# Paired attention heads in two column halves: float32 value products, row totals summed on VectorE

## The chip, the cores and the metric

The kernel runs on one core of one Trainium2 chip as a single program. The metric is the device time of one execution in microseconds (us); lower is better. The core has five engines that run their own instruction streams and meet at semaphores: TensorE (PE in the profile; its weight loads are listed apart as PEld), VectorE (DVE), ScalarE (ACT), GpSimd (POOL) and SyncE (SP), which here only issues DMAs.

## The reference, cut to what matters

The reference is four layers over `x` of shape (2, 1024, 256); each adds a gated attention and a gated feed-forward part to `x`. The change touches two of the four attentions, the one of layer 1 (L1a: 4 heads, RMS-normalised queries and keys, a mask over the context) and the one of layer 3 (L3a: 16 heads). Both do the same thing in each head of 64 columns, over 1024 tokens plus 154 context rows as keys:

```python
dots = jnp.einsum('bhid,bhjd->bhij', q, k) * scale        # 1024 queries x 1178 keys
attn = jax.nn.softmax(dots, axis=-1)
out  = jnp.einsum('bhij,bhjd->bhid', attn, v)
out  = out.transpose(0, 2, 1, 3).reshape(b, n, h * d)
return out @ Wo + bo
```

## The kernel before

Both attentions are built from one class, `Attention`, and one set of functions. The work is cut into **units**: one pair of heads of one batch. L3a has 16 units (8 pairs, 2 batches), L1a has 4. A unit is 40 **slots**. A slot takes one head `h` of the pair, one block `b` of 512 queries and one chunk `c` of up to 128 keys (10 chunks: eight of 128, then 78 and 76), in the order block, head, chunk: `b, h, c = n // 20, (n // 10) % 2, n % 10`. So ten slots in a row, a **group**, finish one head of one block.

What a slot does:

- `multiply_keys` (lines 2000 and 2001): two fp32r products on TensorE put the scores, keys by queries, into one of two banks (`st_bank`). The second carries the low parts and, in 8 extra rows, the query's largest score with a minus sign.
- `attention_act` (2046, 2047): ScalarE takes the exponential from the bank. In L3a it does so twice, once rounded to fp32r (`pt_hi`) and once in float32 (`pt`); in L1a once (`pt`).
- `attention_dve` (2157), L3a only: VectorE subtracts, `pt_lo = pt - pt_hi`.
- `multiply_values` (1987): the product with the values, added up over the ten chunks of a group in one bank, `o_bank`. The stationary operand is the values of one head with a 65th column of ones, so row 65 of the result is the softmax's denominator. In L3a these are three fp32r products (high x high, low x high, high x low), in L1a one float32 product, which the trace records as two weight loads and two matmuls.

`multiply_values` runs 4 slots (L3a) or 2 slots (L1a) behind `multiply_keys`. L1a issues two slots together (keys, keys, side work, values, values), L3a one at a time.

**Side work** lies between them on TensorE at slots set by `side_slots`: projections of the next unit's queries, keys and values (L3a: q0 to v4), the output product of the unit before (o0 to o7, one tile of 128 tokens each), the transposes of the maxima (nA, nB). It uses two `side` banks in turn, each freed by ScalarE or VectorE. Sixteen times in a unit, at every second slot from 8 on, `scores_pe` (1934) computes 128 x 1178 scores of the next unit into three banks, and `largest` (2127) on VectorE reduces them to the row maxima; the next `scores_pe` waits for that (`maxed`).

**End of a group**: ScalarE copies `o_bank` (`keep_group`, 2061); SP moves row 65 to 128 partitions (`move_totals`), VectorE inverts it (`invert_group`), SP writes it to DRAM and reads it back spread over 64 partitions, and GpSimd multiplies (`scale_group`, 2192) into `out_t`, from which o0 to o7 read.

All waits are counted semaphores written out by hand, so the order of work on each engine is the order of the code.

Of the kernel before, what the change touches and what calls it, by code (L numbers as in the profile page):

```python
# [1772 lines left out]
class Attention:  # L1773
# [4 lines left out]
    def __init__(self, nc, sb, psum, sem, projected, gate, split=False, out_t=None):  # L1778
        self.gate, self.split = gate, split
        self.lag = 4 if split else 2  # L1780
        self.slots_together = 1 if split else 2
        self.pt_slots = 5 if split else 4
        self.exp_slots = 4
        self.prepares = 8 if split else 7
# [4 lines left out]
        self.v = sb("v", [P, 2, KEY_CHUNKS, 2, HEAD + 1], F32R if split else F32)  # L1789
        self.pt = sb("pt", [P, 4, BLOCK])  # L1790
        if split:
            self.v_lo = sb("v_lo", [P, 2, KEY_CHUNKS, 2, HEAD + 1], F32R)
            self.pt_hi, self.pt_lo = sb("pt_hi", [P, self.pt_slots, BLOCK], F32R), sb("pt_lo", [P, self.pt_slots, BLOCK], F32R)
            self.v_kept, self.lo_made = sem("v_kept"), sem("lo_made")
# [3 lines left out]
        self.totals = sb("totals", [P, BLOCK // P])  # L1798
        self.inverse = nc.dram_tensor("l3a_inverse" if projected else "l1a_inverse", [1, BLOCK], F32, kind="Internal").ap()
        self.diagonal, self.last_totals = sb("diagonal", [P, BLOCK]), sb("last_totals", [P, BLOCK // P])  # L1800
        self.shared = sb("shared", [HEAD, 2, BLOCK])
# [9 lines left out]
        self.pv_done, self.o_kept, self.moved = sem("pv_done"), sem("o_kept"), sem("moved")  # L1811
# [3 lines left out]
        self.passed_pe, self.last_inverted, self.diagonal_made = sem("passed_pe"), sem("last_inverted"), sem("diagonal_made")  # L1815
        self.parts = Q_PARTS + V_PARTS if projected else ()
        self.first_order = list(self.parts + ("nA",))
        self.order = list(("nB",) + self.parts + FIRST_OUT + ("nA",) + LAST_OUT)
        self.order_of_first = list(self.parts[0:6] + ("nB",) + self.parts[6:] + FIRST_OUT + ("nA",) + LAST_OUT)
# [34 lines left out]
def attention_prepare(pool, chip, a):  # L1854

    ones = lambda ap: pool.memset(ap.bitcast(F32), 1.0).then_inc(a.prepared, 1)
    zeros = lambda ap: pool.memset(ap.bitcast(F32), 0.0).then_inc(a.prepared, 1)
    ones(a.k2[HEAD:HEAD + 8, :, 0, :])
    zeros(a.k2[0:HEAD, :, 1, :])
    zeros(a.q2[0:HEAD, :, 1, :])  # L1860
    pool.wait_ge(a.prepared, 2)
    ones(a.k2[0:8, :, 1, :])
    ones(a.v[:, :, :, :, HEAD:HEAD + 1])
    if a.split:
        zeros(a.v_lo[:, :, :, :, HEAD:HEAD + 1])
    zeros(a.out_t[:, 1, :])
    pool.tensor_scalar(a.minus[:], chip.ident[0:8, 0:8], -1.0, None, ALU.mult).then_inc(a.prepared, 1)
# [7 lines left out]
def number(unit, g):  # L1875

    return unit * GROUPS + (g + 1)


def side_pe(pe, chip, a, uses, name, unit, u, project):  # L1880
# [5 lines left out]
    if name[0] == "n":  # L1886
        h = "AB".index(name[1])
        pe.wait_ge(a.maxed, uses.maxima + (8 if h == 0 else 0))
        ins = pe.transpose(bank[0:8, 0:P], a.maxima[:, h * 8:h * 8 + 8], chip.ident[:])
    elif name == "tr":  # L1890
        pe.wait_ge(a.o_kept, number(unit, GROUPS - 1) + 1)
        for n in range(BLOCK // P):
            ins = pe.matmul(bank[:, n:n + 1], a.out[HEAD:HEAD + 1, 1, n * P:(n + 1) * P], chip.ones[HEAD:HEAD + 1, 0:1], start=True, stop=True)
    elif name == "ts":
        pe.wait_ge(a.diagonal_made, 1)
        ins = pe.matmul(bank[:], chip.ones[:], a.diagonal[:], start=True, stop=True)
    elif name[0] == "o":
        t = int(name[1])
        if t == 0:
            pe.wait_ge(a.ot_done, number(unit, -3) + 3)  # L1900
            project.w_out_ready(pe, unit, u)
        if t == 4:
            pe.wait_ge(a.ot_done, number(unit, -1) + 3)
        ins = pe.matmul(bank[:, 0:D], a.out_t[:, 1 - u, t * P:(t + 1) * P], project.w_out(unit), start=True, stop=True)
    elif name[0] == "e":
        t = int(name[1])
        if t % 4 == 0:
            pe.wait_ge(a.ot_done, number(unit, 1 if t == 0 else 2) + 3)
            if t == 4:
                pe.wait_ge(a.side_read[uses.bank("ts")], uses.read_with("ts"))  # L1910
            project.w_out_ready(pe, unit + 1, 1 - u)
        ins = pe.matmul(bank[:, 0:D], a.out_t[:, u, t * P:(t + 1) * P], project.w_out(unit + 1), start=True, stop=True)
# [5 lines left out]
def scores_pe(pe, a, unit, u, n, mask, uses, project):  # L1918

    h, t = n // 8, n % 8  # L1920
    banks = a.s_bank if unit is not None else a.first_banks[n % 2]
    if n == 0:
# [3 lines left out]
    if unit is not None:  # L1926
        pe.wait_ge(a.maxed, unit * 16 + n)
    elif n >= 2:
        pe.wait_ge(a.maxed, n - 1)
# [10 lines left out]
def score_slot(n):  # L1940

    return 8 + 2 * n
# [5 lines left out]
def side_slots(projected, first):  # L1948

    at = {}  # L1950
    at["nB"] = 8 if first else 1
    if projected:
        for j, name in enumerate(Q_PARTS + V_PARTS):
            at[name] = 2 + j + (first and j >= 6)
    for j, name in enumerate(FIRST_OUT):
        at[name] = 14 + 2 * j
    at["nA"] = 25
    for j, name in enumerate(LAST_OUT):
        at[name] = 28 + 2 * j
    for j, name in enumerate(OWN_FIRST):  # L1960
        at[name] = 36 + j
# [3 lines left out]
def attention_pe(pe, chip, a, unit, u, uses, project, mask=None, following=True):  # L1965
# [9 lines left out]
    def multiply_values(unit, u, n):  # L1975
        b, h, c = n // 20, (n // 10) % 2, n % 10
        row, rows = key_chunk(c)
        if a.split:
            pe.wait_ge(a.lo_made, unit * SLOTS_OF_UNIT + (n + 1 + a.exp_slots))
        else:  # L1980
            pe.wait_ge(a.exped, unit * SLOTS_OF_UNIT + (n + 1 + 2))
        if c == 0:
            pe.wait_ge(a.o_kept, number(unit, n // 10))
        slot = n % a.pt_slots
        parts = ((a.v, a.pt_hi), (a.v_lo, a.pt_hi), (a.v, a.pt_lo)) if a.split else ((a.v, a.pt),)
        for k, (v, pt) in enumerate(parts):
            ins = pe.matmul(a.o_bank[0:HEAD + 1, :], v[0:rows, u, c, h, :], pt[0:rows, slot, :],  # L1987
                            start=c == 0 and k == 0, stop=c == KEY_CHUNKS - 1 and k == len(parts) - 1)
        ins.then_inc(a.pv_done, 1)

    def multiply_keys(n):
        b, h, c = n // 20, (n // 10) % 2, n % 10
        row, rows = key_chunk(c)
        if n == 10:
# [9 lines left out]
    def side_work(n):  # L2004
        for name, slot in slots.items():
            if slot == n and name in uses.names:

                side_pe(pe, chip, a, uses, name, unit, u if name[0] in "oe" else 1 - u, project)
# [7 lines left out]
    for at in range(0, SLOTS_OF_UNIT, a.slots_together):  # L2016
        together = range(at, at + a.slots_together)
        for n in together:
            multiply_keys(n)
        for n in together:  # L2020
            side_work(n)
        for n in together:
            if n >= a.lag:
                multiply_values(unit, u, n - a.lag)
            elif not is_first(unit):
                multiply_values(unit - 1, 1 - u, SLOTS_OF_UNIT + n - a.lag)
    if not following:
        for n in range(SLOTS_OF_UNIT - a.lag, SLOTS_OF_UNIT):
            multiply_values(unit, u, n)


def attention_act(act, a, unit, u, uses, scale, project, mask=None, following=True):
    slots = side_slots(bool(a.parts), is_first(unit))
    for n in range(SLOTS_OF_UNIT):
        b, h, c = n // 20, (n // 10) % 2, n % 10
        row, rows = key_chunk(c)
        act.wait_ge(a.pv_done, unit * SLOTS_OF_UNIT + (n + 1))
        act.wait_ge(a.st_done, unit * SLOTS_OF_UNIT + (n + 1))
        if n % 10 == a.lag and n > 10:
            keep_group(act, a, unit, n // 10 - 1)  # L2040
        if n == a.lag and not is_first(unit):
            keep_group(act, a, unit - 1, GROUPS - 1)
        bias = mask.columns[0:rows, u * 2 + c - 8:u * 2 + c - 7] if mask is not None and c >= 8 else 0.0
        if a.split:
            act.wait_ge(a.lo_made, unit * SLOTS_OF_UNIT + (n + 1))
            act.activation(a.pt_hi[0:rows, n % a.pt_slots, :], a.st_bank[0:rows, n % 2, :], ACT.Exp, bias=bias, scale=scale)  # L2046
        act.activation(a.pt[0:rows, n % 4, :], a.st_bank[0:rows, n % 2, :], ACT.Exp, bias=bias, scale=scale).then_inc(a.exped, 1)  # L2047
        if following:
            for name, slot in slots.items():
                if slot == n and name in uses.names:  # L2050
# [3 lines left out]
    if not following:  # L2054
        keep_group(act, a, unit, GROUPS - 1)


def keep_group(act, a, unit, g):
# [1210 lines left out]
```

## Time and profile before

| what | us |
|---|---|
| time, median of 3 runs | 3154.49 |
| lowest and highest | 3149.79, 3155.48 |
| span of the profiled execution | 3153.9 |
| exponentials of L1a, first to last start | 430.9 to 707.8 |
| exponentials of L3a, first to last start | 1615.7 to 2760.7 |

The span is the time from the first to the last instruction of one profiled execution; that execution has no other time of its own. A row of a timeline gives start and duration of an instruction; matmuls overlap their successors, so the distance from start to start, not the duration, is what one costs TensorE. The granted clock is a share of full speed: 1.00 is 2.4 GHz and 0.50 is 1.2 GHz.

### The profile page before, as it was taken

The numbers are of one execution on the slowest core, as the hardware profiler recorded it, in microseconds if no ns is written. First come the engines' busy times: TensorE is split into PE (matmuls) and PEld (weight loads), VectorE is DVE, ScalarE is ACT, GpSimd is POOL, SyncE is SP. The second block draws the span as 40 slices with busy tenths as digits, with TensorE's granted clock in tenths as the row PEclk, the third lists the DMA queues.
The fourth block names the chain that finished last, engine by engine and source line by source line (L and its number), as shares of the span: only waits on it lengthen the run. The fifth ranks groups of instructions, "written<-read, shape, count | busy, mean of one in ns | idle before, by whom it ended". The sixth has DMA issues, their size and how long they took to land. (4 is left out here: it accounts for less than half of the span.)

```text
span 3153.9 us, 46493 instructions
## 1 busy us (share of the span) xinstructions
PE 2847.3 (90%) x14008; PEld 2140.0 (68%) x14009; DVE 1901.6 (60%) x3606; ACT 1430.5 (45%) x2987; POOL 581.9 (18%) x653
## 2 busy tenths in 40 slices
PE   6796869996998889999779999999999999979997
PEld 4696545555887678999647767666666777646665
DVE  4413555526555444344568888888888888764443
ACT  1232544431211114444347777677677777821111
POOL 0132110001443110000100000000000000006776
PEclk8698879995999789999889999999999999979999
DMA  1343011002322011000011111111111011024655
GB/s 41 104 143 120 1 33 22 24 9 94 105 91 97 16 33 36 14 27 0 11 29 32 27 28 30 24 30 24 34 31 32 22 32 24 11 69 133 162 145 122
DMA packets 152524, 162.28 MB, mean 51 GB/s; under 512 B 41234, under 2 KB 121974, under 8 KB 152118
## 3 DMA queue, kind: packets, MB, share of 16 engines
q1 hardware_dynamic: 114678, 102.40, 12.1%
q0 software_dynamic: 21280, 34.11, 4.7%
q10 hardware_dynamic: 16416, 24.12, 2.3%
q8 instruction: 51, 0.84, 0.1%
q14 instruction: 99, 0.81, 0.1%
HBM read 114.16 MB, written 27.51 MB: 45 GB/s over the span
## 5 line engine op out<-in xcount | busy, mean ns | idle before, releaser
L2046 ACT ACTIVATE l3a_pt_hi<-l3a_banks 128x512 fp32r<-128x512 f32 (+2 forms) x640 | 382.3, 597 | 302.1 <-PE l3a_banks L1987 249.2
L2157 DVE TENSOR_TENSOR l3a_pt_lo<-l3a_pt,l3a_pt_hi 128x512 fp32r<-128x512 f32 (+2 forms) x640 | 469.1, 741 | 65.2 <-ACT l3a_pt L2047 60.5
L2047 ACT ACTIVATE l3a_pt<-l3a_banks 128x512 f32<-128x512 f32 (+2 forms) x640 | 378.1, 591 | 0.0
L2127 DVE TENSOR_REDUCE l3a_maxima<-l3a_banks 128x1 f32<-128x1178 f32 x256 | 351.1, 1374 | 3.5 <-PE l3a_banks L1934 3.3
L1987 PE MATMUL l3a_banks<-l3a_pt_hi,l3a_v 128*65 128x512 f32 (+2 forms) x640 | 287.1, 449 | 5.6 <-DVE l3a_pt_lo L2157 3.2
L2192 POOL TENSOR_TENSOR l3a_out_t<-l3a_out,l3a_shared 64x512 f32<-64x512 f32 x64 | 86.6, 1353 | 1092.1 <-DMA l3a_shared<-l3a_inverse 1092.1
L2000 PE MATMUL l3a_banks<-l3a_q,l3a_k 128*128 128x512 f32 (+2 forms) x640 | 253.6, 396 | 9.8 <-ACT l3a_pt L2047 8.3
L2001 PE MATMUL l3a_banks<-l3a_q,l3a_k 72*128 72x512 f32 (+5 forms) x640 | 253.0, 395 | 0.0
L1987 PE MATMUL l3a_banks<-l3a_pt_hi,l3a_v_lo 128*65 128x512 f32 (+2 forms) x640 | 252.2, 394 | 0.0
L1987 PE MATMUL l3a_banks<-l3a_pt_lo,l3a_v 128*65 128x512 f32 (+2 forms) x640 | 252.1, 394 | 0.0
L1934 PE MATMUL l3a_banks<-l3a_k,l3a_q 128*128 128x512 f32 (+1 forms) x768 | 208.3, 380 | 7.4 <-DVE l3a_maxima L2127 7.4
L1934 PEld LDWEIGHTS l3a_banks<-l3a_k,l3a_q 128*128 128x128 f32 x768 | 142.1, 191 | 41.6 <-DVE l3a_maxima L2127 14.1
L2000 PEld LDWEIGHTS l3a_banks<-l3a_q,l3a_k 128*128 128x128 f32 (+2 forms) x640 | 115.5, 180 | 73.4 <-ACT l3a_pt L2047 10.7
L1610 ACT ACTIVATE l2f_hidden_hi<-l2f_p_h,l2f_b_pair 128x512 fp32r<-128x512 f32 x128 | 89.3, 697 | 150.3 <-PE l2f_p_h L1563 140.0
L2941 POOL DMA_INDIRECT out_dram<-l3f_y_rows,l3f_token_index x96 | 147.8, 1539 | 40.9 <-issue 28.2
L1662 DVE TENSOR_TENSOR l2f_hidden_lo<-l2f_hidden,l2f_hidden_hi 128x512 fp32r<-128x512 f32 x128 | 88.6, 692 | 107.6 <-ACT l2f_hidden L1611 107.6
L1987 PE MATMUL l1a_banks<-l1a_pt,l1a_v 128*65 128x512 f32 (+2 forms) x320 | 151.6, 596 | 1.7 <-ACT l1a_out L2061 1.7
L1002 PE MATMUL l1f_p_h<-l1f_xt_tile,l1f_w 128*128 128x128 f32 x1184 | 142.3, 279 | 7.1 <-issue 6.1
L1002 PEld LDWEIGHTS l1f_p_h<-l1f_xt_tile,l1f_w 128*128 128x128 f32 x1184 | 138.0, 195 | 14.5 <-issue 14.1
L3037 PE MATMUL l3f_p_h<-l3f_xt,l3f_w 128*128 128x320 f32 x512 | 144.8, 436 | 1.2 <-DVE l3f_xt L3199 1.2
L1577 PE MATMUL l2f_p_y<-l2f_w_hi,l2f_hidden_lo 128*128 128x256 f32 x512 | 144.7, 283 | 0.0
L1577 PE MATMUL l2f_p_y<-l2f_w_hi,l2f_hidden_hi 128*128 128x256 f32 x512 | 144.6, 282 | 0.0
(597 smaller groups left out, 5891.8 us busy)
## 6 DMA issues: line engine op xcount, KB each, us to landing
l3f_w<-in_L_ffn_w SPq DMA_DIRECT2D x96, 256.0 KB, 3.6
l0f_w<-in_L_ffn_W ACTq DMA_DIRECT2D x12, 1024.0 KB, 6.7
l1f_w<-in_L_ffn_W ACTq DMA_DIRECT2D x18, 512.0 KB, 4.7
l2f_w<-in_L_ffn_w SPq DMA_DIRECT2D x16, 512.0 KB, 4.6
l3a_q<-l3a_q SPq DMA_DIRECT2D x64, 128.0 KB, 2.3
l3a_k<-l3a_k SPq DMA_DIRECT2D x64, 128.0 KB, 2.3
l3a_shared<-l3a_inverse SPq DMA_DIRECT2D x64, 128.0 KB, 3.2
l0f_w<-in_L_ffn_W SPq DMA_DIRECT2D x4, 1024.0 KB, 7.5
```

Source lines behind the costliest of these rows:

```text
L1002: ins = pe.matmul(p_h[:, bank, (f % 2) * P:(f % 2 + 1) * P], w[:, u, c, f * P:(f + 1) * P], xt_tile[:, c * P:(c + 1) * P], start=c == 0, s ...
L1577: ins = pe.matmul(p_y[:, bank, half * D:(half + 1) * D], h[:, n % 2, f, j * P:(j + 1) * P], a[:, u, 1, f * D:(f + 1) * D], start=f == 0 an ...
L1934: ins = pe.matmul(banks[:, c, 0:end - at], lhs, a.k1[:, u, h, at:end], start=True, stop=not masked)
L1987: ins = pe.matmul(a.o_bank[0:HEAD + 1, :], v[0:rows, u, c, h, :], pt[0:rows, slot, :], start=c == 0 and k == 0, stop=c == KEY_CHUNKS - 1 a ...
L2000: pe.matmul(a.st_bank[0:rows, n % 2, :], a.k1[:, u, h, row:row + rows], a.q1[:, u, h, queries], start=True, stop=False)
L2001: pe.matmul(a.st_bank[0:rows, n % 2, :], a.k2[second, u, h, row:row + rows], a.q2[second, u, h, queries], start=False, stop=True).then_inc ...
L2046: act.activation(a.pt_hi[0:rows, n % a.pt_slots, :], a.st_bank[0:rows, n % 2, :], ACT.Exp, bias=bias, scale=scale)
L2047: act.activation(a.pt[0:rows, n % 4, :], a.st_bank[0:rows, n % 2, :], ACT.Exp, bias=bias, scale=scale).then_inc(a.exped, 1)
L2127: dve.tensor_reduce(a.maxima[:, n:n + 1], banks.rearrange("p a b -> p (a b)")[:, 0:KEYS], AX.X, ALU.max).then_inc(a.maxed, 1)
L2157: dve.tensor_tensor(a.pt_lo[0:rows, slot, :], a.pt[0:rows, n % 4, :], a.pt_hi[0:rows, slot, :].bitcast(F32), ALU.subtract).then_inc(a.lo_m ...
L2941: pool.indirect_dma_start(sums, bass.IndirectOffsetOnAxis(token_index[0:n, u, j:j + 1], 0), y_rows[0:n, u, j, :], None, bounds_check=TOKEN ...
L3037: ins = pe.matmul(p_h[:, k + f, 0:CAP], w[:, u, c, f * P:(f + 1) * P], xt[:, c, u * CAP:(u + 1) * CAP], start=c == 0, stop=c == DC - 1)
```

## The change

In both attentions:

- **Slots in another order.** A slot is now block, chunk, head: `slot_of(n)` gives `n // 20, n % 2, n % 20 // 2`. The two heads of a pair take the same chunk one after the other, and 20 slots finish a block for both heads. Both attentions issue two slots together and run the values two slots behind the keys.
- **Value products.** `multiply_values` issues, for a pair of slots, two float32 products with 64 stationary columns each: head 0 into partitions 0 to 63 of `o_bank`, head 1 into partitions 64 to 127. L3a's `pt_hi`, `pt_lo`, `v_lo` and the second exponential are gone, as is the 65th column.
- **Totals.** VectorE adds each pair's exponentials (128 x 1024) to `sums`, for nine of the ten chunks of a block; for the first chunk ScalarE takes the exponential a second time, straight into `sums`. Once per block, new side work (t0, t1; tr at the end) adds up over the partitions: eight float32 products, each with 128 columns of `sums`, read with a step of four, as stationary operand and one column of ones as moving operand.
- **End of a block** in place of the end of a group: one copy of all 128 rows, one inversion, one write to DRAM, two reads (64 partitions each), one multiplication of 128 x 512 on GpSimd. The DMA that moved row 65 is gone.
- **Outputs** by two tiles at a time: one VectorE addition of 128 x 512 in place of two of 128 x 256 (o0 to o3 in place of o0 to o7).
- L3a keeps four pairs of exponentials (`pairs_kept=4`), L1a two. Some slots of side work move.

```diff
+def slot_of(n):
+    return n // SLOTS_OF_BLOCK, n % 2, n % SLOTS_OF_BLOCK // 2
...
+def totals_pe(pe, chip, a, bank, b):
+    for h in range(2):
+        columns = a.sums[:, b, h, :].rearrange("p (q n) -> p n q", n=BLOCK // P)
+        for n in range(BLOCK // P):
+            at = h * (BLOCK // P) + n
+            ins = pe.matmul(bank[:, at:at + 1], columns[:, n, :], chip.ones[:, 0:1], start=True, stop=True)
+    return ins
...
-    def multiply_values(unit, u, n):
-        b, h, c = n // 20, (n // 10) % 2, n % 10
+    def multiply_values(unit, u, first):
+        b, _, c = slot_of(first)
         row, rows = key_chunk(c)
-        if a.split:
-            pe.wait_ge(a.lo_made, unit * SLOTS_OF_UNIT + (n + 1 + a.exp_slots))
-        else:
-            pe.wait_ge(a.exped, unit * SLOTS_OF_UNIT + (n + 1 + 2))
+        pe.wait_ge(a.exped, unit * SLOTS_OF_UNIT + (first + 2 + 2))
         if c == 0:
-            pe.wait_ge(a.o_kept, number(unit, n // 10))
-        slot = n % a.pt_slots
-        parts = ((a.v, a.pt_hi), (a.v_lo, a.pt_hi), (a.v, a.pt_lo)) if a.split else ((a.v, a.pt),)
-        for k, (v, pt) in enumerate(parts):
-            ins = pe.matmul(a.o_bank[0:HEAD + 1, :], v[0:rows, u, c, h, :], pt[0:rows, slot, :],
-                            start=c == 0 and k == 0, stop=c == KEY_CHUNKS - 1 and k == len(parts) - 1)
-        ins.then_inc(a.pv_done, 1)
+            pe.wait_ge(a.o_kept, number(unit, b))
+        for h in range(2):
+            pe.matmul(a.o_bank[h * HEAD:(h + 1) * HEAD, :], a.v[0:rows, u, c, h, :], a.pt[0:rows, (first + h) % a.pt_slots, :],
+                      start=c == 0, stop=c == KEY_CHUNKS - 1).then_inc(a.pv_done, 1)
...
-        if a.split:
-            act.wait_ge(a.lo_made, unit * SLOTS_OF_UNIT + (n + 1))
-            act.activation(a.pt_hi[0:rows, n % a.pt_slots, :], a.st_bank[0:rows, n % 2, :], ACT.Exp, bias=bias, scale=scale)
-        act.activation(a.pt[0:rows, n % 4, :], a.st_bank[0:rows, n % 2, :], ACT.Exp, bias=bias, scale=scale).then_inc(a.exped, 1)
+        if c == 0:
+            act.activation(a.sums[0:rows, b, h, :], a.st_bank[0:rows, n % 2, :], ACT.Exp, bias=bias, scale=scale)
+        act.activation(a.pt[0:rows, n % a.pt_slots, :], a.st_bank[0:rows, n % 2, :], ACT.Exp, bias=bias, scale=scale).then_inc(a.exped, 1)
...
-        if a.split:
-            slot, rows = n % a.pt_slots, key_chunk(n % 10)[1]
+        b, h, c = slot_of(n)
+        if h == 1 and c > 0:
+            rows, slot = key_chunk(c)[1], (n - 1) % a.pt_slots
+            total = a.sums[0:rows, b, :, :].rearrange("p h q -> p (h q)")
+            dve.wait_ge(a.summed, number(unit, b - 1) * SUMS_OF_BLOCK + (c - 1 + a.pairs_kept))
             dve.wait_ge(a.exped, unit * SLOTS_OF_UNIT + (n + 1 + 2))
-            dve.tensor_tensor(a.pt_lo[0:rows, slot, :], a.pt[0:rows, n % 4, :], a.pt_hi[0:rows, slot, :].bitcast(F32),
-                              ALU.subtract).then_inc(a.lo_made, 1)
+            dve.tensor_tensor(total, total, a.pt[0:rows, slot:slot + 2, :].rearrange("p h q -> p (h q)"), ALU.add).then_inc(a.summed, 1)
```

## Rows read from the trace of the kernel before

**Rows 1.** Windows, one unit of L1a, one of L3a: us, busy (instructions) PE PEld DVE ACT POOL, clock.

```profile
500.00:567.00 67.00, 65.48 (x233) 36.52 (x232) 34.12 (x39) 30.17 (x57) 5.07 (x4) 1.00 0.12 26
...
1687.00:1758.00 71.00, 70.94 (x327) 49.79 (x326) 62.68 (x92) 51.96 (x104) 5.29 (x4) 1.00 0.12 27
```

**Rows 2.** Waits inside one unit of L3a (1687 to 1758): us, times, longest.

```profile
PEld l3a_banks L1987 <- ACT l3a_out L2061: 0.6, 2, 0.3
...
PEld l3a_banks L1934 <- DVE l3a_maxima L2127: 0.4, 1, 0.4
```

**Rows 3.** Groups by line, values: count, busy us, mean ns of one, idle before.

```profile
L1987 PE MATMUL l3a_banks<-l3a_pt_hi,l3a_v 128*65 128x512 f32 (+2 forms) x640 | 287.1, 449 | 5.6 <-DVE l3a_pt_lo L2157 3.2 <-ACT l3a_out L2061 2.1
...
L1987 PE MATMUL l1a_banks<-l1a_pt,l1a_v 128*65 128x512 f32 (+2 forms) x320 | 151.6, 596 | 1.7 <-ACT l1a_out L2061 1.7
```

**Rows 4.** Timeline of TensorE in L3a: a slot, then a transpose with 8 stationary columns.

```profile
2202.43 0.39 PE L2000 MATMUL l3a_banks<-l3a_q,l3a_k 128*128 128x512 f32 x1
...
2202.89 0.39 PE L1987 MATMUL l3a_banks<-l3a_pt_hi,l3a_v 128*65 128x512 f32 x1
...
2203.59 0.39 PE L2000 MATMUL l3a_banks<-l3a_q,l3a_k 128*128 128x512 f32 x1
2203.82 0.39 PE L2001 MATMUL l3a_banks<-l3a_q,l3a_k 72*128 72x512 f32 x1
2204.05 0.27 PE L1889 MATMUL l3a_side<-chip_ident,l3a_maxima 128*8 128x128 f32 x1
2204.08 0.47 PE L1987 MATMUL l3a_banks<-l3a_pt_hi,l3a_v 128*65 128x512 f32 x1
2204.39 0.39 PE L1987 MATMUL l3a_banks<-l3a_pt_hi,l3a_v_lo 128*65 128x512 f32 x1
```

**Rows 5.** Timeline of TensorE in L1a: scores, mask product, two slots' values, keys.

```profile
601.17 0.71 PE L1934 MATMUL l1a_banks<-l1a_k,l1a_q 128*128 128x512 f32 x3
601.72 0.27 PE L1936 MATMUL l1a_banks<-l1a_mask_row,l1a_mask_ones 128*128 128x154 f32 x1
601.83 1.88 PE L1987 MATMUL l1a_banks<-l1a_pt,l1a_v 128*65 128x512 f32 x4
603.14 0.80 PE L2000 MATMUL l1a_banks<-l1a_q,l1a_k 128*128 128x512 f32 x1
603.78 0.40 PE L2001 MATMUL l1a_banks<-l1a_q,l1a_k 128*128 128x512 f32 x1
```

**Rows 6.** Timeline of TensorE in layer 2's attention: float32 products, some with one stationary row.

```profile
1074.84 0.69 PE L1241 MATMUL l2a_pb<-l2a_keys,chip_xt 128*128 128x154 f32 x4
1075.46 0.52 PE L1242 MATMUL l2a_pb<-l2a_column_term,chip_ones 1*128 1x154 f32 x2
1075.91 0.79 PE L1241 MATMUL l2a_pb<-l2a_keys,chip_xt 128*128 128x154 f32 x4
1076.64 0.52 PE L1242 MATMUL l2a_pb<-l2a_column_term,chip_ones 1*128 1x154 f32 x2
```

**Rows 7.** Window over rows 6: us, PE busy (matmuls), granted clock.

```profile
1074.80:1077.10 2.30, 2.30 (x15) 1.00 0.00 0
```

**Rows 8.** Windows of line 1311 (128 x 128 stationary, one moving column): PE, PEld (records), clock.

```profile
1125.00:1127.00 2.00, 2.00 (x20) 2.00 (x19) 1.00 0.00 0
...
1129.00:1131.00 2.00, 2.00 (x11) 2.00 (x11) 0.50 0.04 8
```

**Rows 9.** Groups by line on VectorE and ScalarE.

```profile
L2127 DVE TENSOR_REDUCE l3a_maxima<-l3a_banks 128x1 f32<-128x1178 f32 x256 | 351.1, 1374 | 3.5 <-PE l3a_banks L1934 3.3
...
L2090 DVE TENSOR_TENSOR l3a_q<-l3a_side,l3a_minus 8x1024 fp32r<-8x1024 f32 x32 | 38.7, 1211 | 1.0 <-PE l3a_side L1889 0.5
...
L2047 ACT ACTIVATE l3a_pt<-l3a_banks 128x512 f32<-128x512 f32 (+2 forms) x640 | 378.1, 591 | 0.0
```

**Rows 10.** Timeline of ScalarE in L3a: two exponentials in a row.

```profile
2200.28 0.59 ACT L2046 ACTIVATE l3a_pt_hi<-l3a_banks 78x512 fp32r<-78x512 f32 x1
2200.77 0.58 ACT L2047 ACTIVATE l3a_pt<-l3a_banks 78x512 f32<-78x512 f32 x1
```

More of the change, by code:

```diff
@@ L1862, in attention_prepare @@
     ones(a.k2[0:8, :, 1, :])
[L1863 to L1865 removed]
+    ones(a.sums[:, 1, :, :])
+    zeros(a.out[:, 1, :])
     zeros(a.out_t[:, 1, :])
@@ L1872, in is_first, with number, out_pe @@
     return isinstance(unit, int) and unit == 0
-def number(unit, g):
-    return unit * GROUPS + (g + 1)
+def number(unit, b):
+    return unit * BLOCKS_PER_BATCH + (b + 1)
+def totals_pe(pe, chip, a, bank, b):
[5 more added lines that the diff above has]
+    return ins
+def out_pe(pe, a, bank, parity, t, w_out):
+    for i in range(2):
+        ins = pe.matmul(bank[:, i * D:(i + 1) * D], a.out_t[:, parity, (t + i) * P:(t + i + 1) * P], w_out, start=True, stop=True)
+    return ins
 def side_pe(pe, chip, a, uses, name, unit, u, project):
@@ L1886, in side_pe @@
     if name[0] == "n":
[L1887 to L1893, printed above, removed]
+        b = "AB".index(name[1])
@@ L1894, in side_pe @@
+        pe.wait_ge(a.maxed, uses.maxima + (8 if b == 0 else 0))
+        ins = pe.transpose(bank[0:8, 0:P], a.maxima[:, b * 8:b * 8 + 8], chip.ident[:])
+    elif name in ("t0", "t1", "tr"):
+        pe.wait_ge(a.summed, number(unit, {"t0": 0, "t1": -1, "tr": 1}[name]) * SUMS_OF_BLOCK + a.pairs_kept)
+        ins = totals_pe(pe, chip, a, bank, 0 if name == "t0" else 1)
     elif name == "ts":
         pe.wait_ge(a.diagonal_made, 1)
-        ins = pe.matmul(bank[:], chip.ones[:], a.diagonal[:], start=True, stop=True)
+        for h in range(2):
+            ins = pe.matmul(bank[h * HEAD:(h + 1) * HEAD, :], chip.ones[:, 0:HEAD], a.sums[:, 0, h, :], start=True, stop=True)
@@ L1905, in side_pe @@
     elif name[0] == "e":
[L1906 to L1912, printed above, removed]
+        j = int(name[1])
+        if j == 0:
+            pe.wait_ge(a.ot_done, number(unit, 0) + 3)
@@ L1915, in side_pe, with scores_pe @@
     ins.then_inc(a.side_done, 1)
[L1918 to L1922, printed above, removed]
+def scores_pe(pe, a, unit, u, m, mask, uses, project):
+    h, t = maxima_tile(m)
+    banks = a.s_bank if unit is not None else a.first_banks[m % 2]
+    if m == 0:
         project.keys_ready(pe, 0 if unit is None else unit, uses)
@@ L1951, in side_slots @@
     at["nB"] = 8 if first else 1
+    at["t1"] = 7
     if projected:
         for j, name in enumerate(Q_PARTS + V_PARTS):
[L1954 to L1961, printed above, removed]
+            at[name] = 2 + j + (j >= 5) + (first and j >= 5)
+    at["o0"], at["o1"] = 16, 19
+    at["t0"], at["nA"] = 23, 25
+    at["o2"], at["o3"] = 29, 33
+    at["e0"], at["e1"] = 36, 38
     return at
@@ L2004, in side_work @@
     def side_work(n):
-        for name, slot in slots.items():
-            if slot == n and name in uses.names:
-                side_pe(pe, chip, a, uses, name, unit, u if name[0] in "oe" else 1 - u, project)
+        for name in uses.names:
+            if slots[name] == n:
+                side_pe(pe, chip, a, uses, name, unit, u if name[0] in "oet" or name == "nB" else 1 - u, project)
         if is_first(unit) and n < len(OWN_SCORES):
@@ L2196, in attention_pool @@
 def attention_pool(pool, a, unit, u):
-    scale_group(pool, a, number(unit, -1), 3, 1 - u)
-    for g in range(GROUPS - 1):
-        scale_group(pool, a, number(unit, g), g, u)
+    scale_block(pool, a, number(unit, -1), 1, 1 - u)
+    scale_block(pool, a, number(unit, 0), 0, u)
 def attention_sync(sp, a, unit, u, following=True, extra=None):
```

261 lines of the change are left out of this document (127 added, 134 removed).

## The prediction

> **What bounds the kernel now.** I read the windows of single units first. In a unit of L3a TensorE is busy 70.94 of 71 us at a granted clock of 1.00, the upper of the two levels (2.4 GHz); VectorE has 62.68 and ScalarE 51.96. In a unit of L1a TensorE has 65.48 of 67 and the others about half [rows 1]. Then the waits: inside that L3a unit TensorE waits 0.6 us for ScalarE's copies and 0.4 us for the maxima, next to nothing [rows 2]. So in both attentions TensorE's stream of matmuls sets the time. What the change frees on ScalarE and VectorE is worth nothing by itself; only TensorE's sum counts, until another engine passes it.
>
> Third, the timelines, for what one matmul costs from start to start. In L3a a slot goes from 2202.43 to 2203.59: five fp32r matmuls in 1.16 us, 0.232 each, though each lasts 0.39 [rows 4]. In L1a the values of two slots are four records (two for each float32 product). They start at 601.83; the second key product starts at 603.78, so the first started to stream one 0.23 earlier, at 603.55 (its record begins early, while it waits). That is 1.72 us, 0.43 a record, 0.86 a product [rows 5]. The three score products of `scores_pe` take 0.55 [rows 5].
>
> **What goes.** L3a: 3 x 640 fp32r value matmuls (one of the three groups stands in [rows 3]) x 0.232 = 445.4 us. L1a: 160 float32 products (320 records, [rows 3]) x 0.86 = 137.6 us. Together 583.0. The second exponentials, the subtractions, and the low parts of the values lie under TensorE: 0.
>
> **What comes, first: the totals.** t0, t1 and tr are used 33 times in L3a (two in each of 16 units and one at the end) and 9 times in L1a. A use is eight float32 products, 16 records, with a 128 x 128 stationary operand and one moving column. Layer 2 has such records: 20 in 2.00 us, so 0.10 each [rows 8]. 42 x 16 x 0.10 = 67 us. Row 65 gave the totals for nothing, since 64 and 65 columns stream the same 512 moving columns. That the stationary columns are read with a step of four stands in no row; between 0.10 and twice that the term is 67 to 134, and I take the row.
>
> **What comes, second: the values.** 400 pairs of slots (320 and 80), each with two float32 products in different halves of the array's columns, at X us. This is the term that decides, and no row of the trace has two matmuls side by side. Bounds: if the halves don't overlap at all, X is two products of rows 5, 1.72. If they overlap wholly, it is one, 0.86. Between them stands what the order in the stream gives. Each product is two loads with two matmuls, so the stream is: head 0 first, head 0 second, head 1 first, head 1 second. Every timeline here has matmuls starting in the order of issue. If that holds across the halves, head 1's first can run only beside head 0's second, and the pair takes three of the four times 0.43: 1.29. The next pair can't fill the ends, because four full-width key products lie between. I take 1.29.
>
> To this comes the change of shape, twice in a pair: from 128 stationary columns to 64 and back. Two rows bound it. Where layer 2 goes from 128 stationary rows to one row and back, the records run 0.73 us for four passes and 0.45 for two; a 154-column pass is 154/512 of 0.43, 0.13, so there are 0.21 and 0.19 us too much at each change [rows 6], at clock 1.00 [rows 7]. Where L3a puts in a transpose with 8 stationary columns, the key product before it keeps its 0.23 and the next value product starts to stream 0.11 later (2204.39 less 0.23), which is about its 128 columns: nothing lost [rows 4]. The mask product of L1a, padded to 128 rows, costs 0.11 and leaves no gap either [rows 5]. One row is of another kind of matmul, the other of another kind of cut, so I take the middle, 0.10 a change, and keep 0 and 0.20. X = 1.29 + 0.20 = 1.49; 400 x 1.49 = 596 us.
>
> The Trainium skill (TensorEngine Tiling (Array Packing), Key Properties) has a rule that speaks against the change: changing the tiling mode, not just the tile, drains TensorE. The 0.19 to 0.21 of layer 2 agree with it. By that rule at the price of those rows, X would be 1.69 and the sum 80 us more.
>
> **Small terms.** In the first pair of a block ScalarE has four exponentials: they start 0.62 us into the pair and come 0.49 apart [rows 10], so they end at about 2.7; TensorE reaches the next key products at 4 x 0.232 + 1.49 = 2.4 where no scores lie between. 0.3 us for each of 20 first blocks, 6 us. At each end the totals, the diagonal and the last product grow by about 1.5 us, twice: 3. Row 65's DMA, the halved GpSimd products and SP's fewer waits lie ten or more slots ahead of o0 and o2, which wait for them: 0; without that cover a late block would hold up its output products by about a DMA.
>
> **The cover.** VectorE gets an addition of 128 x 1024 for each pair; the nearest row, 8 x 1024, took 1.211, and a reduction of maxima took 1.374 [rows 9]: 2.59 us a pair while scores run, beside TensorE's 0.93 + 0.55 + 1.49 = 2.97. It stays hidden by 0.4. Behind the addition in VectorE's stream is the next reduction, for which the next `scores_pe` waits; behind the copy of `o_bank` on ScalarE the exponentials, with 0.591 each [rows 9] and about 0.65 a slot in place of 1.2. Neither is late at X = 1.49.
>
> **Sum**, against the span of 3153.9 (0.6 under the median of 3154.49): 3153.9 - 583.0 + 67.2 + 596 + 9 = 3243.1. **Predicted: 3243 us, 2.8% slower.** The breakeven is X = 1.27; each 0.1 us of X is 40 us.
>
> **Rivals.**
>
> *The halves run wholly side by side (faster).* One mechanism: head 1's first matmul starts beside head 0's first, so X is 0.86 and the changes of shape. Alone that gives 2991 without them. But then TensorE's scored pair takes 2.34 us, under VectorE's 2.59, and VectorE becomes the bound there: 0.25 us on 16 pairs of some 18 units is 72 us, so 3063. With 0.20 a change X is 1.26 and the time 3151. It decides from X under 1.27. For it: nothing in the trace forbids it. Against it: starts in order in every row. The Trainium skill (TensorE: Matmul & The Clock Gate, Part 3) bears on it: matmuls in different column groups run concurrently, a few ns apart, yet start and end in issue order. No run here shows it so far; with each float32 product as one matmul it would be this rival, with its two passes issued in turn it is my forecast.
>
> *The halves don't overlap.* X is 1.72 with changes at 0 to 0.20, so 1.72 to 2.12: 3335 to 3495. For it: no row shows two matmuls at once. Against it: the two products share neither columns nor partitions of the result.
>
> *Staggered, and the change of shape costs nothing.* X = 1.29 gives 3163, about where it was.
>
> *The clock falls behind the totals.* On layer 2's one-column products it was 1.00 for the first 2 us and 0.50 (1.2 GHz) in the window from 1129 [rows 8], where a record takes 0.18 instead of 0.10. A use of totals lasts 1.6 us between dense work, so I count 0; if all of them ran at the lower level it would be 54 us more.
>
> **How the numbers follow.** About 0.2% is what a measurement of this kernel can tell from no change. Staggered with a price for the change: 0.39, all slower, own range 3170 to 3325. Not overlapped: 0.20, slower. Wholly side by side: 0.32, of which 0.02 lie within 0.2%, the rest faster. Staggered without a price: 0.09, of which 0.03 faster (cheaper small terms), 0.04 the same, 0.02 slower. So faster 0.33, same 0.06, slower 0.61. The range 3055 to 3360 holds the forecast case, nearly all of the side-by-side case, and the cheapest third of the not overlapped one; what it leaves out is about 0.17.
>
> **What will show it.** In a timeline of L3a the distance from a pair's first value record to the next key product: about 1.5 (mine), near 0.9 to 1.2 (side by side) or 1.7 and more (one after the other); whether head 1's first record starts with head 0's first or with its second. The gaps at the two changes of shape. Totals of 16 records in 1.6 us. The addition at 1.2 us, and waits of the score products for the maxima: few in my case, many side by side. The granted clock in units of L3a: still 1.00. I am wrong if X is below 1.27, or if another engine's row, not TensorE's, ends the waits.

## The result and the profile after

The changed kernel took 3283.66 us (median of 4 runs, 3279.13 to 3286.23) beside 3152.40 for the kernel before (4 runs, 3149.79 to 3155.48): a ratio of 1.0413, 95% interval 1.0399 to 1.0426, so 4.1% slower. The profiled execution has a span of 3277.4 us at a mean granted clock of 0.903; before it was 3153.9 at 0.932, so 123.5 us have to be found.

Where they lie is read from the first and the last exponential of each attention. The rows of ScalarE on the exponentials of L3a, first of before, then of after (count, ns, first and last start):

```profile
L2047 ACT ACTIVATE l3a_pt<-l3a_banks x640: 582/592/617, 1615.7 to 2760.7; 128x512 f32<-128x512 f32 x128, 78x512 f32<-78x512 f32 x32
```

```profile
L2062 ACT ACTIVATE l3a_pt<-l3a_banks x640: 582/597/654, 1608.6 to 2881.2; 128x512 f32<-128x512 f32 x128, 78x512 f32<-78x512 f32 x32
```

L3a went from 1145.0 to 1272.6 us, 127.6 more. L1a went from 276.9 (430.9 to 707.8) to 278.0 (422.6 to 700.6), 1.1 more. Everything else together is 5 us shorter.

Windows over one unit of each attention in after, in the columns of [rows 1]:

```profile
492.00:562.00 70.00, 68.28 (x270) 40.44 (x269) 53.11 (x54) 33.03 (x62) 3.35 (x2) 0.90 0.10 25
2200.00:2279.00 79.00, 78.95 (x313) 45.94 (x313) 53.16 (x54) 31.01 (x60) 2.54 (x2) 0.91 0.08 19
```

In L3a TensorE is as full as before, 78.95 of 79 us, while VectorE and ScalarE have become emptier; in L1a VectorE does more than it did, but stays far under TensorE. TensorE's stream is still the bound. What is new is the clock, 0.90 and 0.91 where [rows 1] had 1.00. Over the whole of L3a and of L1a it is 0.92 and 0.92; before, it was 0.99 and 0.98.

The waits in a stretch of L3a of after (2300 to 2380): us, times, longest:

```profile
DVE l3a_maxima L2136 <- PE l3a_banks L1955: 14.4, 10, 4.6
...
PEld l3a_banks L1955 <- DVE l3a_maxima L2136: 0.7, 1, 0.7
```

VectorE waits for TensorE's scores, 14.4 us, and TensorE hardly for VectorE's maxima, 0.7. The addition of 128 x 1024 took 1.227 us on average and the reduction 1.381: the cover that the prediction counted on held.

The timeline of TensorE in L3a of after, a pair of slots without side work and then a use of totals (start, us, line, tiles, records):

```profile
2307.69 0.50 PE L2013 MATMUL l3a_banks<-l3a_q,l3a_k 128*128 128x512 f32 x1
...
2308.73 0.70 PE L1955 MATMUL l3a_banks<-l3a_k,l3a_q 128*128 128x512 f32 x3
2309.37 1.08 PE L2001 MATMUL l3a_banks<-l3a_pt,l3a_v 76*64 76x512 f32 x4
2310.38 0.50 PE L2013 MATMUL l3a_banks<-l3a_q,l3a_k 128*128 128x512 f32 x1
...
2311.41 0.71 PE L1955 MATMUL l3a_banks<-l3a_k,l3a_q 128*128 128x512 f32 x3
2311.96 3.83 PE L1890 MATMUL l3a_side<-chip_ones,l3a_sums 128*128 128x1 f32 x16
2315.72 1.98 PE L2001 MATMUL l3a_banks<-l3a_pt,l3a_v 128*64 128x512 f32 x4
2317.62 0.80 PE L2013 MATMUL l3a_banks<-l3a_q,l3a_k 128*128 128x512 f32 x1
...
2319.50 1.18 PE L1955 MATMUL l3a_banks<-l3a_k,l3a_q 128*128 128x512 f32 x3
2320.48 0.41 PE L1910 MATMUL l3a_side<-chip_ident,l3a_maxima 128*8 128x128 f32 x1
```

Three things stand in it. A pair takes 2310.38 - 2307.69 = 2.69 us; less four key products (0.93) and the scores (0.55) X is 1.21. The 16 records of the totals take 3.76 us, 0.235 each, where [rows 8] had 0.10. And behind them the same four value records take 1.90 in place of 1.01, the four key products 1.88 (2317.62 to 2319.50) in place of 1.04, the scores 0.98 in place of 0.55: the clock has fallen. Windows of TensorE over that place (us, busy, granted clock):

```profile
2312.00:2314.00 2.00, 2.00 (x11) 1.00 0.00 0
2314.00:2316.00 2.00, 2.00 (x10) 0.54 0.00 0
2316.00:2318.00 2.00, 2.00 (x5) 0.50 0.07 2
2318.00:2320.00 2.00, 2.00 (x6) 0.50 0.13 31
2320.00:2322.00 2.00, 2.00 (x9) 0.76 0.33 100
```

The records of the totals come as slowly at 1.00 as at 0.54 (11 and 10 in 2 us). The clock is still at 0.50 from 2318 to 2320, when the totals have long ended, and at 0.76 in the window after.

How the four value records lie is seen in narrow windows (PE and PEld of one answer each):

```profile
2309.36 0.20 PEld L2001 LDWEIGHTS l3a_banks<-l3a_pt,l3a_v 76*64 76x64 f32 x4 [0.21 <-issue]
...
2309.37 0.65 PE L2001 MATMUL l3a_banks<-l3a_pt,l3a_v 76*64 76x512 f32 x2
...
2309.85 0.60 PE L2001 MATMUL l3a_banks<-l3a_pt,l3a_v 76*64 76x512 f32 x2
```

All four loads are done within 0.20 us, and the matmuls start two at a time, 0.48 apart: both heads' first ones, then both second ones. Two float32 products stream in the time of one.

### The profile page after: what moved, and what is told of

The parts are those of the page before. It is cut to its first block and busy times, and to the rows that moved or that the text cites. A ratio compares the mean times of both kernels' runs of the same rounds, so it can differ in the third digit from the quotient of the medians.

```text
span 3277.4 us, 45208 instructions
## 1 busy us (share of the span) xinstructions
PE 2979.3 (91%) x14028; PEld 2097.5 (64%) x14029; DVE 1853.7 (57%) x3078; ACT 1112.8 (34%) x2307; POOL 529.7 (16%) x614
## 5 line engine op out<-in xcount | busy, mean ns | idle before, releaser
L2062 ACT ACTIVATE l3a_pt<-l3a_banks 128x512 f32<-128x512 f32 (+2 forms) x640 | 364.2, 598 | 581.7 <-PE l3a_banks L2014 578.1
L2001 PE MATMUL l3a_banks<-l3a_pt,l3a_v 128*64 128x512 f32 (+2 forms) x1280 | 374.6, 666 | 0.0
L2175 DVE TENSOR_TENSOR l3a_sums<-l3a_sums,l3a_pt 128x1024 f32<-128x1024 f32 (+2 forms) x288 | 353.2, 1227 | 24.4 <-ACT l3a_pt L2062 14.2
L2013 PE MATMUL l3a_banks<-l3a_q,l3a_k 128*128 128x512 f32 (+2 forms) x640 | 304.1, 475 | 4.7 <-ACT l3a_pt L2062 2.9
L2014 PE MATMUL l3a_banks<-l3a_q,l3a_k 72*128 72x512 f32 (+5 forms) x640 | 269.2, 421 | 0.0
L2205 POOL TENSOR_TENSOR l3a_out_t<-l3a_out,l3a_shared 128x512 f32<-128x512 f32 x32 | 41.8, 1308 | 1247.0 <-DMA l3a_shared<-l3a_inverse 1247.0
L1577 PE MATMUL l2f_p_y<-l2f_w_lo,l2f_hidden_hi 128*128 128x256 f32 x512 | 143.5, 280 | 0.0
L2014 PEld LDWEIGHTS l3a_banks<-l3a_q,l3a_k 72*128 72x128 f32 (+5 forms) x640 | 126.0, 197 | 18.3
L1890 PEld LDWEIGHTS l3a_side<-chip_ones,l3a_sums 128*128 128x128 f32 x528 | 125.7, 328 | 6.4 <-issue 5.1
L1890 PE MATMUL l3a_side<-chip_ones,l3a_sums 128*128 128x1 f32 x528 | 126.8, 370 | 1.6 <-DVE l3a_sums L2175 0.2
```

The costliest lines, as they stand in the source:

```text
L1577: ins = pe.matmul(p_y[:, bank, half * D:(half + 1) * D], h[:, n % 2, f, j * P:(j + 1) * P], a[:, u, 1, f * D:(f + 1) * D], start=f == 0 an ...
L1890: ins = pe.matmul(bank[:, at:at + 1], columns[:, n, :], chip.ones[:, 0:1], start=True, stop=True)
L2001: pe.matmul(a.o_bank[h * HEAD:(h + 1) * HEAD, :], a.v[0:rows, u, c, h, :], a.pt[0:rows, (first + h) % a.pt_slots, :], start=c == 0, stop=c ...
L2013: pe.matmul(a.st_bank[0:rows, n % 2, :], a.k1[:, u, h, row:row + rows], a.q1[:, u, h, queries], start=True, stop=False)
L2014: pe.matmul(a.st_bank[0:rows, n % 2, :], a.k2[second, u, h, row:row + rows], a.q2[second, u, h, queries], start=False, stop=True).then_inc ...
L2062: act.activation(a.pt[0:rows, n % a.pt_slots, :], a.st_bank[0:rows, n % 2, :], ACT.Exp, bias=bias, scale=scale).then_inc(a.exped, 1)
```

## Experiments

My theory after the result: the values run wholly side by side, and what makes the kernel slower is the totals, twice, by their own length (a stationary operand read in steps of four columns) and by the clock that falls behind them. Rivals: the one-column records are slow whatever the step; the clock falls for another reason, such as the values with their half-empty columns; the changes of shape, not the totals, carry the loss.

### The totals: their step, their moving columns, their number

**e1_contig** reads the sums in runs of 128 adjacent columns; the DMA that returns the inverses and the diagonal follow the new order.

```diff
-        columns = a.sums[:, b, h, :].rearrange("p (q n) -> p n q", n=BLOCK // P)
+        columns = a.sums[:, b, h, :].rearrange("p (n q) -> p n q", n=BLOCK // P)
```

> The totals read their 128 stationary columns next to each other instead of with a step of four; nothing else of the products changes (the small write to DRAM is turned to match). Theory (the step is what makes a use of totals 3.76 us instead of the 1.6 forecast): a record falls from about 0.21 to 0.10 us at the full clock, a use to 1.6 to 2.0 us, 42 uses give back at least 67 us, so 3215 or less; if the shorter stretch also spares the fall of the clock behind it, some 110 us more, near 3105. Rival (the one-column product itself is slow here, whatever the step): a use stays near 3.8 us and the time at 3283.

**e2_wide** keeps the step of four and gives each totals product 64 moving columns of ones in place of one.

```diff
-            ins = pe.matmul(bank[:, at:at + 1], columns[:, n, :], chip.ones[:, 0:1], start=True, stop=True)
+            ins = pe.matmul(bank[:, at * 64:at * 64 + 64], columns[:, n, :], chip.ones[:, 0:64], start=True, stop=True)
...
```

> Each product of the totals moves 64 columns of ones in place of one; the step of four stays. Theory (the clock falls because one moving column leaves the array nearly idle): the weight loads still set the pace, 0.20 a record, a use takes about 3.2 us, but the granted clock stays at 1.00 behind it, and the 2.6 us that the dense work behind each use loses come back: 42 x (2.6 + 0.5) is 130 us, so about 3155. Rival (the clock falls for the weight loads or for the changes of shape, not for the single column): clock 0.50 behind each use as before and 3283 or a little more.

**e3_contig_wide** has both edits.

> Both edits at once: columns next to each other and 64 moving columns. If step and clock are two separate prices, their gains add up: a use of 1.6 us at clock 1.00, 67 + 130 us less, 3085 to 3105, below the kernel before. If the step alone explains the fall of the clock (a shorter stretch), this is no faster than the run with the step alone.

**e4_few_totals** leaves seven of the eight products of a use out (the one that remains has the step of four).

```diff
-        for n in range(BLOCK // P):
+        for n in range(1 - h):
...
```

> One of the eight products of each use of totals is issued and its result used for all (seven eighths of the totals are left out). Theory (step and clock of the totals are the whole loss): clock 1.00 through the units, 42 x (3.76 + 2.6 - 0.4) is 250 us less, near 3035, the time that the values side by side are worth. Rival (the clock falls because of the value products and their changes of shape): only the 3.3 us of the stretch itself go, 140 us, near 3145, with the clock still at 0.50 in places.

| kernel | us, median (runs) | ratio to before | a use of totals, us | clock in L3a, in L1a |
|---|---|---|---|---|
| after | 3283.66 (4) | 1.0413 [1.0399, 1.0426] | 3.76 | 0.92, 0.92 |
| e1_contig | 3138.82 (10) | 0.9959 [0.9944, 0.9974] | 1.81 | 0.98, 0.97 |
| e2_wide | 3241.36 (4) | 1.0287 [1.0263, 1.0311] | 3.87 | 0.97, 0.93 |
| e3_contig_wide | 3133.31 (4) | 0.9944 [0.9926, 0.9961] | about 1.9 | 0.99, 0.96 |
| e4_few_totals | 3071.20 (4) | 0.9740 [0.9720, 0.9759] | 0.48 | 0.99, 0.97 |

The loads of the totals' stationary operands (ns: least, median, most), first in after, then in e1_contig:

```profile
L1890 PEld LDWEIGHTS l3a_side<-chip_ones,l3a_sums x528: 307/329/332, 1636.1 to 2887.4; 128*128 128x128 f32 x176
```

```profile
L1890 PEld LDWEIGHTS l3a_side<-chip_ones,l3a_sums x528: 186/192/338, 1617.9 to 2747.3; 128*128 128x128 f32 x176
```

The timeline of TensorE at a use in e1_contig, and a window behind it (2306 to 2310):

```profile
2303.76 1.88 PE L1890 MATMUL l3a_side<-chip_ones,l3a_sums 128*128 128x1 f32 x16
2305.57 1.08 PE L2001 MATMUL l3a_banks<-l3a_pt,l3a_v 128*64 128x512 f32 x4
2306.58 0.49 PE L2013 MATMUL l3a_banks<-l3a_q,l3a_k 128*128 128x512 f32 x1
```

```profile
2306.00:2310.00 4.00, 4.00 (x19) 1.00 0.12 1
```

The one edit of the step takes 145 us off. A load goes from 329 to 192 ns, a record from 0.235 to 0.113 us, a use from 3.76 to 1.81. 42 uses x 1.95 are 82 us; the remaining 63 I put down to the clock, which stays at 1.00 behind this use (1.00 in the window shown). In the whole trace the clock falls during a use, or within 2 us of its end, at all 42 uses of after and at 11 of e1_contig. So the one-column records are not slow as such, and the values with their half columns, which e1_contig still has, don't by themselves bring the clock down. Of the two times expected, the measured one is nearer to that with the clock spared.

e4_few_totals agrees from the other side: 212 us less than after, of which 42 x (3.76 - 0.48) = 138 are the records themselves, and 74 are left for the clock, which falls at 4 of the 42 uses. The time lies nearer to the theory's 3035 than to the rival's 3145, but the theory had counted 109 us (42 x 2.6) for the clock.

e2_wide is the miss. Its uses in the timeline, a quiet one and one with a fall, and the windows over both:

```profile
2258.39 3.94 PE L1890 MATMUL l3a_side<-chip_ones,l3a_sums 128*128 128x64 f32 x16
2262.26 1.08 PE L2001 MATMUL l3a_banks<-l3a_pt,l3a_v 128*64 128x512 f32 x4
...
2289.86 3.88 PE L1890 MATMUL l3a_side<-chip_ones,l3a_sums 128*128 128x64 f32 x16
2293.67 1.77 PE L2001 MATMUL l3a_banks<-l3a_pt,l3a_v 128*64 128x512 f32 x4
```

```profile
2258.00:2262.00 4.00, 3.88 (x19) 1.00 0.36 83
2262.00:2266.00 4.00, 4.00 (x23) 1.00 0.04 1
...
2290.00:2293.00 3.00, 3.00 (x15) 1.00 0.00 0
2294.00:2297.00 3.00, 3.00 (x8) 0.50 0.05 1
```

A record takes 0.24 us with 64 moving columns as with one: the load sets it. So the columns are free, and by my theory of the clock they should have kept it up everywhere. They did so behind one use and not behind the other: the clock falls at 22 of the 42 uses, and the gain was 42 us, not some 130. That the totals and the fall belong together is borne out by e1 and e4; what in the totals tips the clock is not settled by e2. With adjacent columns the 64 add little in time (e3 beside e1: 5 us, intervals overlapping), though the clock falls at 4 uses in place of 11. So the two gains don't add up to the 3085 to 3105 expected of separate prices: the step alone carries nearly all of both.

### The values: one half, twice, and in another order

**e5_one_half** puts both heads into the same column half from the second chunk on, so only the first pair of a block can lie side by side.

```diff
-            pe.matmul(a.o_bank[h * HEAD:(h + 1) * HEAD, :], a.v[0:rows, u, c, h, :], a.pt[0:rows, (first + h) % a.pt_slots, :],
...
+            half = h if c == 0 else 0
+            pe.matmul(a.o_bank[half * HEAD:(half + 1) * HEAD, :], a.v[0:rows, u, c, h, :], a.pt[0:rows, (first + h) % a.pt_slots, :],
...
```

> From the second chunk on, both heads' value products write the same column half (head 1 is added to head 0, so the attention is not computed); nothing else changes. Theory (two halves run wholly side by side): without it a pair's four records take four times 0.43, X grows from 1.21 by 0.86, nine of ten pairs, 360 pairs: about 310 us more, 3590. Rival (the halves are only staggered, as forecast): X grows by 0.43, 155 us more, 3440. Rival (the halves never overlap and the records only look so): unchanged.

**e6_values_twice** issues the two value products of a pair twice (head 0, head 1, head 0, head 1).

```diff
...
+        for h in range(2):
+            pe.matmul(a.o_bank[h * HEAD:(h + 1) * HEAD, :], a.v[0:rows, u, c, h, :], a.pt[0:rows, (first + h) % a.pt_slots, :],
+                      start=False, stop=c == KEY_CHUNKS - 1).then_inc(a.pv_done, 1)
```

> Each pair's two value products are issued twice in a row, so that four products stand between the two changes of shape (the attention is doubled, not computed). Theory (side by side, 0.35 us of X is the price of the two changes): X grows by 0.86 only, from 1.21 to 2.07, 400 x 0.86 = 344 us more, near 3627. Rival (a pair costs 1.21 by itself, the changes nothing): X doubles, 484 us more, near 3767.

**e8_values_grouped** does the same work as e6 in the order head 0, head 0, head 1, head 1.

> As in the run with the value products issued twice, but head 0 twice and then head 1 twice (the attention is doubled, not computed). If each half takes its own matmuls from the stream as far ahead as needed, the order is no matter and the time stays at that run's 3588. If matmuls start in the order of issue, head 1's first can run only beside the last of head 0's four: seven times 0.43 a pair instead of four, 400 x 1.29 = 516 us more, near 4100. A limited look ahead lies between.

| kernel | us, median (runs) | ratio to before | read from the timeline |
|---|---|---|---|
| e5_one_half | 3555.03 (2) | 1.1295 [1.1234, 1.1355] | values 1.86 in place of 1.01 |
| e6_values_twice | 3588.04 (2) | 1.1399 [1.1366, 1.1432] | pair 3.54 in place of 2.69 |
| e8_values_grouped | 3593.43 (2) | 1.1405 [1.1384, 1.1426] | as e6 |

Timeline of TensorE in e5_one_half:

```profile
2403.51 1.93 PE L2002 MATMUL l3a_banks<-l3a_pt,l3a_v 128*64 128x512 f32 x4
2405.37 0.50 PE L2014 MATMUL l3a_banks<-l3a_q,l3a_k 128*128 128x512 f32 x1
```

and in e6_values_twice, one whole pair:

```profile
2424.78 0.50 PE L2016 MATMUL l3a_banks<-l3a_q,l3a_k 128*128 128x512 f32 x1
...
2425.82 0.70 PE L1955 MATMUL l3a_banks<-l3a_k,l3a_q 128*128 128x512 f32 x3
2426.45 1.08 PE L2001 MATMUL l3a_banks<-l3a_pt,l3a_v 128*64 128x512 f32 x4
2427.36 1.03 PE L2004 MATMUL l3a_banks<-l3a_pt,l3a_v 128*64 128x512 f32 x4
2428.32 0.49 PE L2016 MATMUL l3a_banks<-l3a_q,l3a_k 128*128 128x512 f32 x1
```

In one half the same four records take 0.85 us longer, which is one float32 product of [rows 5]. So the halves of after hide a whole product, not half of one: a staggered pair would have lost only 0.43 here. e6 gives the other part. A second pair of products adds 3.54 - 2.69 = 0.85 us, pure streaming. The first pair costs X = 1.21, so 1.21 - 0.86 = 0.35 is paid once per visit, for going from 128 stationary columns to 64 and back; 0.17 each if both cost the same. It is not the price of running side by side, since in e5 the four records leave the same gap (1.86 less four times 0.43 is 0.14, and 1.01 less 0.86 is 0.15), nor that of changing between fp32r and float32, since in [rows 5] float32 values with 65 columns stand between fp32r products and lose nothing. In time e6 added 304 us where 400 x 0.85 would be 340, and e5 271 where 360 of the 400 pairs x 0.85 would be 306. The traces hold most of the difference: outside the totals, both attentions together have 214 us at the lower clock in after, 189 in e5 and 161 in e6, of which the dense work loses about half (1.90 in place of 1.01), and TensorE idles 19 us in after, 12 in e5 and 14 in e6. That makes some 20 us for e5 and some 30 for e6.

In e8_values_grouped the order of issue is such that head 0's second product stands ahead of head 1's first. Line 2001 is each head's first product and line 2003 its second (TensorE's matmuls, then its loads):

```profile
2425.49 1.09 PE L2001 MATMUL l3a_banks<-l3a_pt,l3a_v 128*64 128x512 f32 x4
2426.40 1.04 PE L2003 MATMUL l3a_banks<-l3a_pt,l3a_v 128*64 128x512 f32 x4
2427.36 0.51 PE L2015 MATMUL l3a_banks<-l3a_q,l3a_k 128*128 128x512 f32 x1
```

```profile
2425.49 0.20 PEld L2001 LDWEIGHTS l3a_banks<-l3a_pt,l3a_v 128*64 128x64 f32 x4 [0.19 <-ACT l3a_pt L2064]
2425.97 0.15 PEld L2003 LDWEIGHTS l3a_banks<-l3a_pt,l3a_v 128*64 128x64 f32 x2 [0.28 <-issue]
```

Both heads' first products load and run together, and only then both second ones: head 1's first has passed head 0's second, which was issued before it. Over these eight records each half takes its own matmuls in order, and neither waits for an earlier one of the other half.

### A version that beats both kernels

**e7_dense** makes the totals with the sums as the moving operand: 64 stationary columns of ones and 512 moving columns, one head in each column half, in the stream right before the values. ScalarE copies the rows out, SP's queue moves them to 128 partitions, and VectorE inverts them five slots later. The last use keeps the old form.

```diff
-        ins = totals_pe(pe, chip, a, bank, 0 if name == "t0" else 1)
+        if name == "tr":
+            ins = totals_pe(pe, chip, a, bank, 1)
+        else:
+            for h in range(2):
+                ins = pe.matmul(bank[h * HEAD:(h + 1) * HEAD, :], chip.ones[:, 0:HEAD], a.sums[:, int(name[1]), h, :], start=True, stop=True)
...
```

> The sums become the moving operand: 64 columns of ones stationary, 512 moving columns a head, the two heads in the two column halves right before the value products, so a use is four records instead of 16. ScalarE copies the two rows of totals, SP moves them to 128 partitions, VectorE inverts them five slots later, the rest is as after the change. Theory (stationary loads and a nearly idle array are the price of the totals): a use costs about 1.0 us at clock 1.00, and the time is that of the run with one product in eight, 3071, less its 0.4 a use plus 1.0: about 3095, some 40 below the run with neighbouring and 64 moving columns. Rival (the longer way of the totals, one more DMA and one more copy, delays the output products): 3133 or more.

It took 3095.62 us (5 runs), ratio 0.9824 [0.9810, 0.9838]: 1.8% faster than the kernel before, 188 us faster than the changed one, and at the 3095 that the theory expected. Timeline of TensorE at a use, and windows over the whole of L1a and L3a:

```profile
2266.38 0.71 PE L1961 MATMUL l3a_banks<-l3a_k,l3a_q 128*128 128x512 f32 x3
2267.02 1.08 PE L1919 MATMUL l3a_side<-l3a_sums,chip_ones 128*64 128x512 f32 x4
2267.93 1.03 PE L2007 MATMUL l3a_banks<-l3a_pt,l3a_v 128*64 128x512 f32 x4
2268.89 0.50 PE L2019 MATMUL l3a_banks<-l3a_q,l3a_k 128*128 128x512 f32 x1
```

```profile
425.00:676.00 251.00, 239.38 (x975) 0.98 0.10 23
1585.00:2700.00 1115.00, 1098.21 (x4627) 1.00 0.12 28
```

From the scores to the next keys it is 2.51 us with a use and 1.65 without one in after (2308.73 to 2310.38): a use costs 0.86, without a change of shape of its own. The clock of L3a is 1.00 and falls at 1 of the 40 uses of the new form.

## Why the prediction was near, and which of its steps failed

The direction and, within 41 us, the size came out as forecast, but by steps that offset each other, which is luck: the likeliest mechanism was the wrong one, and the totals, taken at the low end, and the clock, taken at nothing, made up for it.

| term | predicted | measured |
|---|---|---|
| value products of before, removed | -583.0 | not measured apart |
| values of 400 pairs | +596 (X = 1.49) | +484 (X = 1.21) |
| totals of 42 uses | +67 | +158 (3.76 each) |
| clock behind the totals | 0 (at most 54) | about +90 |
| small terms | +9 | -26 left over, with what was removed |

The +90 is read from the trace's clock. In both attentions together after has 249 us at 0.50, of which 34 lie under the totals themselves; before has 27. The other 188 us are dense work, which loses about half of such time. 3153.9 - 583 + 484 + 158 + 90 is 3303 without the small terms, 26 above the span of 3277.4; with the predicted 9 it would be 3312, 35 too much. Of that TensorE's idle time holds 9 (28 us in both attentions before, 19 in after); the rest, in the removed or the small terms, stays open.

**The step that failed** is "head 1's first can run only beside head 0's second". I took it from timelines in which no two matmuls could run side by side, so their starts in the order of issue said nothing of halves. The pair takes the two passes of one product, 0.86, not three of four, 1.29: 172 us too much. The bound from below had named the right value, and the rival of halves wholly side by side was this mechanism. The Trainium skill (TensorE: Matmul & The Clock Gate, Part 3: Packing small matmuls) says that tiles in the array run concurrently while matmuls start and end strictly in issue order; the first half agrees with the 1.01 us of after, the second does not agree with e8_values_grouped, where line 2001's four matmuls start from 2425.49 on and line 2003's, one head's issued between them, only from 2426.40.

**The changes of shape** were under-sized: 0.10 each taken, 0.35 for the two measured. The row for it was there: layer 2's one-row products lost 0.21 and 0.19 at the two changes that the prediction read (the first change of [rows 6], 1074.84 to 1075.46, only some 0.09), and the transposes with 8 stationary columns, which lose nothing [rows 4], were no guide. Taking the middle of two rows with different causes cost 60 us. The Trainium skill (TensorEngine Tiling (Array Packing), Key Properties) says that a change of tiling mode drains the engine. The 0.35 us a visit and its absence between the totals and the values of e7_dense agree with it.

**The totals** were mis-sized: 0.10 us a record from [rows 8], 0.235 measured. The upper bound of the range, for the step of four that no row showed, was twice the row, 134 us; the step cost even more than that. [rows 8] was right for adjacent columns (0.113 in e1_contig).

**The clock** was a rival, and I counted it at 0 because a use was to last 1.6 us. It lasts 3.8, and my bound of 54 us had the wrong place: one-column records with the step of four lose nothing at the lower level, the dense work behind them does. At the use shown the values, the four keys and the scores behind it lost 0.89, 0.84 and 0.43 us, 2.2 in all; over 42 uses that is 91, near the 90 of the table. The differences of e1 and e4 leave less, 63 and 74; the clock still falls at 11 and 4 uses there, and TensorE idles 26 and 33 us in the attentions, beside 19 in after. The prediction also misread its row. Between the two windows of [rows 8] stands this one:

```profile
1127.00:1129.00 2.00, 2.00 (x20) 2.00 (x19) 0.97 0.00 0
```

So in layer 2 the clock held from 1125 to nearly 1129, about 4 us of one-column records, not for the first 2 only.

**What held:** TensorE's stream as the bound; the cover of VectorE, since 2.61 us of addition and reduction lie under a pair of 2.69, though by 0.08 and not by 0.4. With the values at X = 1.21 and the totals at the 67 us of [rows 8] the sum of the prediction gives 3131: the halves by themselves were worth a gain, and the totals with the clock behind them reversed the sign. e7_dense, with 40 uses at 0.86, two of the old form and the clock up, comes out at 3153.9 - 583 + 484 + 40 x 0.86 + 2 x 3.76 + 9 = 3106, measured 3095.62.

Open stay what exactly in the totals brings the clock down (64 moving columns kept it up only at 20 of 42 uses), and some 15 of the 35 us by which e5 stayed under 0.85 us a pair.

## What to carry to other kernels

Two float32 products of 64 stationary columns in the two column halves took the time of one here, but each visit from full-width work cost about a third of a microsecond, so put several such products into one visit. For a sum over partitions try the large operand moving past columns of ones: a use cost 0.86 us here, beside 1.81 with the large operand stationary and 3.76 with it stationary and read with a step of four. Where a few microseconds of small products stand in a dense stream, read the granted clock of the stretch behind them, and price that too.

## What was not expected of the hardware

- The stationary operand's step matters: 128 float32 columns with a step of four loaded in 329 ns, adjacent ones in 192, and a record took 0.235 us with it and 0.113 without. 64 moving columns in place of one were nearly free: 0.24 and about 0.12.
- The two column halves keep their order each for itself: a matmul issued later for one half started before an earlier one for the other (e8_values_grouped), and the order of issue changed nothing in time, 3593.43 and 3588.04 us.
- The granted clock fell to 0.50 in a stretch in which TensorE was busy all the time by the profile (11 one-column records in 2 us), at every one of the 42 uses of after, and at the use shown was back at 1.00 only after values, keys and scores had run at the lower level (1.2 GHz).
